# The end of a fused conv / attention / expert kernel: expert outputs on ScalarE's DMA queue, the final product in two halves of the array, the expert loop one group deeper, eight weight buffers

## What was changed

Its parts are these.

1. The weights go into eight buffers instead of six, each loaded as two transfers of 1 MB with rows of 8 KB (before: one of 2 MB with rows of 16 KB). The buffers lie elsewhere: group 0's in memory that is free once the first half of the last batch's tanh is done, 1 to 4 in the tanh slots, 5 in memory that is free with the last context product, 6 in the attention sums, 7 in memory that is free after the pooled product. The stages `W` and their conditions in `plan()` are new accordingly.
2. The selector and the biases are loaded before the gate's softmax (stage `EC`), not after the pooled product.
3. On PE the transposes (`turn`) and the second product (`down`) are separate, and `down` runs a group behind `turn`. `HS`, `HT` and the transpose's PSUM bank are doubled, DVE copies a group's result after the next group's transpose.
4. The final inputs are released by groups 8, 10, 10 and 12. They are loaded in halves of 2048 tokens, and the second half of P goes to partitions 64 to 127.
5. The expert outputs are saved and loaded again by DMAs issued on ACT, the load twice (partitions 0 to 63 and 64 to 127).
6. The final product takes chunk c of the first half and of the second half as a pair, one on rows 0 to 63 of the array and one on rows 64 to 127, with one semaphore step for both. Output is saved by pieces of 1024 tokens.

```diff
-    for i in range(6):
-        behind = [("PE", "TR", 4 * ends[BATCH - 1, 1] + 3, PER - 1)]
-        if i >= 2:
-            behind.append(("SP", "ln", "g1", BATCH - 1, NCH - 1))
-        if i == 5:
-            behind.append(("DVE", "FAd", BATCH - 1, 1, PER - 1))
+    late = [("PE", "TR", 4 * ends[BATCH - 1, 1] + 3, PER - 1)]
+    for i in range(8):
+        if i == 0:
+            behind = [t_end(BATCH - 1, 0)] + c_end(BATCH - 2, 1)
+        elif i < 5:
+            behind = late + ([("SP", "ln", "g1", BATCH - 1, NCH - 1)] if i > 2 else [])
+        elif i == 5:
+            behind = late + c_end(BATCH - 1, 1)
+        elif i == 6:
+            behind = [("DVE", "FAd", BATCH - 1, 1, PER - 1)]
+        else:
+            behind = [("DVE", "g12", BATCH - 1, 3)]
         put("SP", "W", (i,), 0.1, behind, 3, 8.0)
+    put("SP", "EC", (), 0.3, [("PE", "g1", BATCH - 1, NCH - 1), ("SP", "sa", BATCH - 1, 1, PER - 1)], 0, 3.0)
...
             def load_experts(g):
-                sp.dma_start(WG[g % len(WG)], wg[g]).then_inc(s_w[g % len(WG)], 16)
+                for i in range(2):
+                    sp.dma_start(WG[g % len(WG)][i], wg[g][:, SUP * i:SUP * i + SUP]).then_inc(s_w[g % len(WG)], 16)
...
-            for b, free in enumerate((11, 12, 13, 15)):
+            for b, free in enumerate((8, 10, 10, 12)):
                 sp.wait_ge(s_wu, free)
-                sp.dma_start(YF[b], y2_dram[b]).then_inc(s_fl[b], 16)
-                sp.dma_start(PF[b], p_dram[b]).then_inc(s_fl[b], 16)
-
-            sp.wait_ge(s_oc, GRP)
-            eo_v = eo_dram.rearrange("b (g q) o -> q b g o", q=4)
-            for q in range(4):
-                sp.dma_start(eo_v[q], ES[32 * q:32 * q + BATCH, :, :]).then_inc(s_eo, 16)
-            sp.wait_ge(s_eo, 64)
-            sp.dma_start(EO, eo_dram.rearrange("b e o -> e b o")).then_inc(s_eol, 16)
+                for i in range(2):
+                    h = slice(SUP * i, SUP * i + SUP)
+                    sp.dma_start(YF[b][i], y2_dram[b][:, h]).then_inc(s_fl[b], 16)
+                    sp.dma_start(PF[b][EXP * i:EXP * i + EXP, :], p_dram[b][:, h]).then_inc(s_fl[b], 16)
...
+            act.wait_ge(s_oc, GRP)
+            eo_v = eo_dram.rearrange("b (g q) o -> q b g o", q=4)
+            for q in range(4):
+                act.dma_start(eo_v[q], ES[32 * q:32 * q + BATCH, :, :]).then_inc(s_eo, 16)
+            act.wait_ge(s_eo, 64)
+            for u in range(2):
+                act.dma_start(EO[EXP * u:EXP * u + EXP, :, :], eo_dram.rearrange("b e o -> e b o")).then_inc(s_eol, 16)
...
             for g in range(GRP):
                 if g + 1 < GRP:
                     up(g + 1)
-                down(g)
+                turn(g)
+                if g:
+                    down(g - 1)
+            down(GRP - 1)
...
-                for ch in range(NCH):
-                    i = NCH * b + ch
+                for c in range(PER):
+                    i = NCH * b + 2 * c
                     if i >= 8:
-                        pe.wait_ge(s_fa, i - 7)
-                    mm(PS[:, i % 8, :], EO[:, b, :], PF[b][:, CHUNK * ch:CHUNK * ch + CHUNK], start=True, stop=True)\
-                        .then_inc(s_fm, 1)
+                        pe.wait_ge(s_fa, i - 6)
+                    for u in range(2):
+                        h = slice(EXP * u, EXP * u + EXP)
+                        last = mm(PS[:, (i + u) % 8, :], EO[h, b, :], PF[b][h, CHUNK * c:CHUNK * c + CHUNK], start=True, stop=True)
+                    last.then_inc(s_fm, 2)
```

More of the change, by code:

```diff
@@ L533, in hybrid_kernel @@
         ad = AD[:, :, :].rearrange("p a b -> p (a b)")
[L534 to L545 removed]
+        vt = VT[:, :, :].rearrange("p i c -> p (i c)")
+        WG = [(F[:, 0:SUP], xta(0))] + [(flat[:, TOK * i:TOK * i + SUP], flat[:, TOK * i + SUP:TOK * i + TOK]) for i in range(4)]
+        WG += [(F[:, SUP:TOK], xta(1)), (AD[:, 0, :], AD[:, 1, :]), (vt[:, 0:SUP], vt[:, SUP:TOK])]
+        W1G = [w[0].rearrange("p (e h) -> p e h", e=4) for w in WG]
+        W2G = [w[1].rearrange("p (e c o) -> p e c o", e=4, c=4) for w in WG]
+        SELB = XR[0:EXP, :, :].rearrange("p a b -> p (a b)")
+        B1A = RD[0:EXP, :]
+        B2A = SA[0:EXP, 0, 0:OUT]
+        HS = [T1[:, :], SA[:, 1, :]]
+        HT = [T2[:, :].rearrange("p (c m) -> p c m", c=4), EB[:, 0, :].rearrange("p (c m) -> p c m", c=4)]
+        ES = E1[:, 0:SUP].rearrange("p (g o) -> p g o", o=OUT)
+        EO = XC[:, :].rearrange("p (b o) -> p b o", b=BATCH)
+        YF = [(XP[:, 0:SUP], XP[:, SUP:TOK]), (E2N[:, 0:SUP], E2N[:, SUP:TOK]), WG[0], WG[2]]
+        PF = [E1[:, SUP:TOK], WG[1][0], WG[1][1], WG[3][0]]
         PS = ctx.enter_context(nc.psum_tensor("ps", [128, 8, 512], f32))
@@ L876, in _ @@
                 act.wait_ge(s_h, g + 1)
-                if g >= 1:
-                    act.wait_ge(s_ht, g)
-                nc.scalar.activation(HS, PS[:, g % 2, :], ACT.Gelu).then_inc(s_g, 1)
+                if g >= 2:
+                    act.wait_ge(s_ht, g - 1)
+                nc.scalar.activation(HS[g % 2], PS[:, g % 2, :], ACT.Gelu).then_inc(s_g, 1)
+            act.wait_ge(s_oc, GRP)
[5 more added lines that the diff above has]
+                act.dma_start(EO[EXP * u:EXP * u + EXP, :, :], eo_dram.rearrange("b e o -> e b o")).then_inc(s_eol, 16)
         @block.tensor
@@ L1076, in up, with turn @@
                 last.then_inc(s_h, 1)
-            def down(g):
-                pe.wait_ge(s_g, g + 1)
-                if g >= 1:
-                    pe.wait_ge(s_htc, g)
-                for c in range(4):
-                    last = nc.tensor.transpose(PS[:, 2, BLK * c:BLK * c + BLK], HS[:, BLK * c:BLK * c + BLK], pk("ident"))
-                last.then_inc(s_ht, 1)
+            def turn(g):
+                pe.wait_ge(s_g, g + 1)
+                if g >= 2:
+                    pe.wait_ge(s_htc, g - 1)
+                for c in range(4):
+                    last = nc.tensor.transpose(PS[:, 2 + g % 2, BLK * c:BLK * c + BLK], HS[g % 2][:, BLK * c:BLK * c + BLK],
+                                               pk("ident"))
+                last.then_inc(s_ht, 1)
+            def down(g):
                 pe.wait_ge(s_htc, g + 1)
```

80 lines of the change are left out of this document (42 added, 38 removed).

## What the kernel has to compute

```python
logits = jnp.einsum('bsd,ed->bse', x, gate_w) + gate_b          # 64 experts
probs = jax.nn.softmax(logits, axis=1)                          # over the tokens
vals, idx = jax.lax.top_k(probs.transpose(0, 2, 1), K)          # K = 8 tokens an expert
pooled = jnp.einsum('bked,bke->bed', gathered, topv)            # (4, 64, 128)
h = gelu(einsum('ebd,edh->ebh', [pooled, 1], weight1))          # 128 -> 512
out = einsum('ebh,eho->ebo', [h, 1], weight2)                   # 512 -> 128
outputs[b, idx] += out * topv                                   # scattered back to the tokens
result = t + outputs
```

## The kernel as it stood

| | us |
|---|---|
| median of 3 runs (lowest, highest) | 6101.0 (6096.64, 6113.83) |
| the profiled execution, its own time | 6108.65 |
| span of that execution | 6106.9 |
| PE busy in the span | 5355.0 (88%) |
| ACT busy | 4961.1 (81%) |
| DVE busy | 2142.9 (35%) |
| last tanh work of the attention ends | about 5847 |
| pooled product done | 5916 |
| first expert product starts, last expert result copied | 5922.3, 6008.0 |
| final product | 6046.9 to 6102 |

### Its profile

One profiled execution on the slowest core, in us unless ns is written; L12 is line 12 of the kernel. 1 busy time (PEld: TensorE's weight loads), 2 busy tenths in 40 slices (PEclk: granted clock), 3 DMA queues, 4 the chain that ended last, 5 costly groups with the idle time before them and its releaser, 6 DMA issues. The chain is left out here.

```text
span 6106.9 us, 73564 instructions
## 1 busy us (share of the span) xinstructions
PE 5355.0 (88%) x29588; PEld 1758.1 (29%) x29588; DVE 2142.9 (35%) x3588; ACT 4961.1 (81%) x4234; POOL 2007.3 (33%) x1644
## 2 busy tenths in 40 slices
PE   6999988999999987999999987999999987666656
PEld 2233332223333332222333332222333332111122
DVE  8621246531131247551221247551321243000232
ACT  0127959999989969999959969999959969999920
POOL 0275441124444431114464431114464441111100
PEclk7999999999999998999999998999999999888966
DMA  0000000000000010000000010000000000000037
GB/s 25 1 14 8 11 28 1 1 1 4 8 18 8 8 42 8 1 1 3 13 14 8 8 42 8 1 1 1 15 14 4 11 28 11 0 1 1 11 144 235
DMA packets 31282, 115.99 MB, mean 19 GB/s; under 512 B 4512, under 2 KB 5088, under 8 KB 25632
## 3 DMA queue, kind: packets, MB, share of 16 engines
q1 hardware_dynamic: 30944, 111.30, 5.5%
HBM read 81.60 MB, written 29.49 MB: 18 GB/s over the span
## 5 line engine op out<-in xcount | busy, mean ns | idle before, releaser
L839 ACT ACTIVATE tanh_slots<-query_part,key_part 128x2048 f32<-128x2048 f32 (+41 forms) x3072 | 4173.6, 1471 | 181.1 <-DVE key_part L1234 111.8
L899 PE MATMUL ps<-tanh_slots,packed 128*32 128x512 f32 (+2 forms) x18432 | 2087.0, 590 | 423.2 <-ACT tanh_slots L839 413.6
L792 POOL TENSOR_TENSOR context_and_exp_sums<-context_and_exp_sums,exp_scores 128x512 f32<-128x512 f32 (+3 forms) x544 | 635.6, 1188 | 1958.7 <-ACT exp_scores L851 1593.3
L899 PEld LDWEIGHTS ps<-tanh_slots,packed 128*32 128x32 f32 x18432 | 542.3, 114 | 1796.8 <-ACT tanh_slots L839 921.6
L860 ACT ACTIVATE _tokens_second_and_probs<-ps 128x1024 f32<-128x1024 f32 x512 | 541.0, 1057 | 606.0 <-PE ps L927 416.7
L805 POOL TENSOR_TENSOR conv_prob_sums<-conv_prob_sums,_tokens_second_and_probs 128x512 f32<-128x512 f32 x480 | 615.9, 1283 | 1192.9 <-ACT _tokens_second_and_probs L860 1184.9
L937 PE MATMUL ps<-_tokens_second_and_probs,asm_tokens 128*128 128x512 f32 x2048 | 999.5, 614 | 1.8 <-DVE tmp_low L1152 1.7
L1296 DVE TENSOR_REDUCE row_max_parts<-ps 128x1 f32<-128x512 f32 x1024 | 623.8, 681 | 309.5 <-PE ps L1015 309.4
L1146 DVE TENSOR_TENSOR context_and_exp_sums<-context_and_exp_sums,ps 128x512 f32<-128x512 f32 (+3 forms) x544 | 346.2, 639 | 877.1 <-PE ps L910 876.2
L807 POOL TENSOR_TENSOR conv_prob_sums<-conv_prob_sums,_tokens_second_and_probs 128x512 f32<-128x512 f32 x480 | 618.0, 1287 | 37.6
L923 PE MATMUL ps<-e_twice,e_and_minus_max 64*128 64x512 f32 x2048 | 582.8, 646 | 34.3 <-ACT _tokens_second_and_probs L860 24.0
(11 more groups left out here) (146 smaller groups left out, 2565.8 us busy)
## 6 DMA issues: line engine op xcount, KB each, us to landing
tanh_slots<-in_wg SPq DMA_DIRECT2D x12, 2048.0 KB, 11.3
y_scratch<-residual_chunks SPq DMA_DIRECT2D x64, 256.0 KB, 2.0
residual_chunks<-y_scratch SPq DMA_DIRECT2D x64, 256.0 KB, 2.8
residual_chunks<-in_x SPq DMA_DIRECT2D x32, 256.0 KB, 2.7
query_part<-in_x SPq DMA_DIRECT2D x4, 1024.0 KB, 5.0
normed_tokens_first<-in_x SPq DMA_DIRECT2D x4, 1024.0 KB, 7.0
p_scratch<-e_twice SPq DMA_DIRECT2D x4, 1024.0 KB, 6.7
query_part<-in_wg SPq DMA_DIRECT2D x2, 2048.0 KB, 14.0
```

Source lines behind the costliest of these rows:

```text
L792: pool.tensor_tensor(dst, dst, src, ALU.add).then_inc(s_ds, 1)
L839: nc.scalar.activation(S[:, 4 * (R % 2) + k, q:SUP], F[:, SUP * blk.s + q:SUP * blk.s + SUP], ACT.Tanh, bias=keypart(blk.b, kg, kg + 1)).t ...
L899: last = mm(PS[32 * k:32 * k + 32, t, off:CHUNK], w2k[:, g, :], S[:, 4 * (R % 2) + k, CHUNK * t + off:CHUNK * t + CHUNK], start=(g == 0), ...
```

## Expected

It saw no single bound: a latency, a PE-DVE ping-pong, a queue and PE at half clock. +7.1 - 6.05 - 13.5 - 15.7 - 28.3 = -56.4 us from 6101.0 gave 6044.6, said as 6045, range 6029 to 6066.

## Timing with the edit

The kernel now needs 0.67% less time.

The changed kernel takes 6069.7 us (median of 5 runs, 6057.0 to 6071.89), the kernel before 6101.0 beside it (now over 5 runs, 6096.64 to 6113.83). The ratio is 0.9933, 95% interval [0.9919, 0.9947]: faster by 0.53 to 0.81%. The medians differ by 31 us, the two profiled executions by 39 (spans 6106.9 and 6067.9), and the ratio stands for 41 us. The forecast was 6045, with a range from 6029 to 6066, so the measured median lies 3.7 us above the range and 25 above the forecast; a gain of 39 us, as between the profiles, would lie inside the range.

What follows compares the result with a forecast made beforehand.

Steps and rivals of the forecast that it cites:

- The expert outputs: Saves and reload between expert loop and final product: 23.2 us instead of 38.9, a term of -15.7 us.
- I take 46: Loading the 12.6 MB of final inputs behind group 15, from 5979: 46 us, to 6025.
- the middle case: Expert outputs' four saves and two reloads each wait about 2.6 us for a large transfer's piece; ready at 6018.7; chance 0.40.
- rival (b): Expert outputs still wait for the final inputs; PE starts at 6030 to 6040, time 6056 to 6066; chance 0.30.
- The final product: Last stage on PE and DVE: pairs raise the clock after six pairs, 27.4 us against 55.7, -28.3 us.
- The expert loop: Expert groups on PE: 4.0 us a group instead of 4.87, 72.2 us against 85.7, -13.5 us.
- Last chunk and selector: Gate's last chunk delayed by weight groups queued around its save, +7.1 us; selector and biases loaded during gate's softmax, -6.05 us.
- The tail: From the last add to the span's end: stays 4.3 us, a term of 0.
- Rival (c): Expert outputs' small transfers pass at once, PE starts final product at 6008; time 6037, down to 6028; chance 0.25.
- Rival (d): Weights and inputs from 5939.6 on: rows of 8 KB halve the DMA rate; slower, 6120; chance 0.03.

## Review

### Why the prediction missed

By medians the forecast missed by 25 us, between the profiled executions by 17.5 (-38.9 for -56.4). One term is 25.5 off, and the others give 8 back.

**The expert outputs: the failed step.** The prediction said of the inputs "halves of P on both partition halves relieve it somewhat, I take 46", and of the small transfers "I take the middle case, in which each small transfer waits for a piece of a large one". The first was wrong outright: the inputs moved at 208 GB/s and took 56 us, its own upper figure of 55, since two transfers to 64 partitions each are no better than one. The second chose the wrong unit: the wait is one large row for each small row, not one for each transfer. The four saves are 256 rows of 512 B. In any 10 us from 6000 to 6030 the DMA records hold some 70 of them, evenly spread, beside some 250 rows of 8 KB on 16 DMA engines, 16 an engine. The records don't name the engine, but beside its rows each save has left four records of 4 B, and each of the reload's two transfers sixteen, so I read a save as lying on four engines. That makes one small row for each large one, and 64 x 0.62 = 40 us, which fits the 42.13. This is a reading; shown is that the saves need 7.1 us without SP's rows, 44.8 beside rows of 0.62 us and 18.9 beside rows of 0.31 (5991.32 to 6010.22), for which the same count gives 64 x 0.31 = 20. The Trainium skill, "DMA: Bandwidth & Descriptors", section "Why a DMA increments its semaphore by 16 and not by 1", has it that a transfer of this kind uses the largest number of engines, up to 16, that divides the outermost size of both its sides. For a save of four partitions that is four; the records of 4 B agree. The prediction had this case as rival (b), for just this reason, at 0.30 against 0.40, and gave it a final start of 6030 to 6040 (measured 6040.29) and 6056 to 6066 (measured 6069.7, its inputs being later than it took them). Both costs stood in the earlier trace rows, full share at 230 GB/s, and were argued down.

**The final product: right mechanism, two sizes off.** Forecast 27.4, measured 21.85. The clock rose 4 us after the first pair, not after six pairs (11.6 us), which was an assumption without a row, and DVE's adds follow one another at 0.60 us (eight in 4.86, the last one's 0.68 included), not 0.72. The 0.71 that the prediction gave beside the earlier trace rows isn't in them either: 21.42 us for 32 adds are 0.67. What the prediction said of the clock, that 64 rows alone don't take it up and pairs do, held; the runs add that it takes both halves at work, paired by the program or not. Its remark that the Trainium skill's rule on the clock disagrees with the earlier trace rows stands, and two more runs now show it.

**The expert loop: right, size off by 3.3.** A group takes 4.02 us for 4.0. The clock rose at 5932, 9 us after the start, not 17. PE had no gaps in those 9 us where before it had one, from 5931.0 to 5931.8; whether this is the reason was not tested.

**Last chunk and selector**: +6.5 for +7.1, -6.0 for -6.05, by the mechanism given. Undoing it moved the chunk by 7.1 us. The weights never made PE wait.

**The tail**: 5.8 for 4.3. DVE now finishes 2.1 MB of output in 4.78 us, 439 GB/s, and DMA moves 404 in that stretch, so the outputs' queue grows. That this is the 1.5 us is worked out, not tested. The prediction had compared their 19.5 us with a slower DVE.

Rival (c), small transfers that pass at once beside the inputs, was not met in any run. Rival (d), rows of 8 KB at half the rate, is refuted by the 417 GB/s of the weights.

### What to carry to other kernels

Where a stretch has DMA at full share and about half the GB/s of its neighbours, look for a transfer that reaches only half of the partitions, and lay the tensor out so that one transfer reaches all 128, before moving transfers between queues or issuing them earlier. That edit alone, in the kernel before, gave as much as the six parts of the change; 22 us of it came from the transfers and 31 from the final product, whose work it spread over both halves of the array. A small transfer on a second queue isn't free of the first queue's rows: as an estimate, cost it by its rows on one DMA engine (64 here, if four engines share 256) times the duration of a large row, and check by holding the large ones back. Where a product fills half of the array at the low clock, give some of the work to the other half.

### What the runs showed of the hardware

- Final inputs of which a third goes to 64 partitions at a time moved at 208 to 218 GB/s in two kernels (to one half and the other in turn) and 230 in the kernel before (to partitions 0 to 63 alone), and rows of 8 KB for 128 partitions were slowed with them: a median of about 0.62 us for 0.31 (the changed kernel). With one transfer to all 128 partitions it was 419. In one stretch, with the inputs held back at first, it was 304.
- PE busy without a gap on one half of the array, for 24 us (two runs, one for each half) and for 55 us (rows 0 to 63), stayed at clock 0.5 (1.2 GHz). Over all runs it went to 1.0 (2.4 GHz) 2.1 to 6.1 us after both halves had work (4.2 in the changed kernel), and then stayed there for 12 us with one half alone.
- Four saves of 32 KB take 7.1 us alone, 18.9 beside rows of 8 KB at 0.31 us each, 44.8 beside such rows at 0.62. Issued on SP behind these rows, the saves were through no later than from ACT's queue (reload issued at 6035.14 for 6036.43).
- VectorE's adds of 128x512 from PSUM follow at 0.60 us though one takes 0.68 to 0.69.
